# Two graph attention layers on eight cores: early own masks, work moved between engines at both ends, and two loads issued sooner

### Which function is being tuned?

```python
# x (8192, 64), adj (8192, 8192) of 0 and 1, sparse
def layer_0(h, adj, a):
    e = h @ a[:64] + (h @ a[64:]).T
    e = where(e > 0, e, 0.2 * e)
    att = softmax(where(adj > 0, e, -9e15), axis=1)
    return relu(att @ h)

def layer_1(x, adj, W, a):
    h = x @ W
    e = leaky_relu((h @ a[:64, 0])[:, None] + (h @ a[64:, 0])[None, :], 0.01)
    att = softmax(where(adj > 0, e, -1e12), axis=1)
    return elu(att @ h)

x = layernorm(x + layer_0(x, adj, a0))
x = layernorm(x + layer_1(x, adj, W, a1))
```

### What was edited?

GpSimd issues load 1 ahead of the products of v and load 2 just before them, where both stood behind them. Masks of the first two own steps of the last pass are made ahead of those of the last four rows steps (ORDER). In the last unit, ScalarE squares the rows for the variance and makes the casts of the plus parts that VectorE made; the exponentials of the unit before come earlier (LAST_PLACES), and the last projection stands right behind its transposition on TensorE. The plus matmuls of the last two steps no longer wait for the minus parts, and run step by step. The sum over h's last four blocks goes from TensorE to GpSimd, as does one addition at the end. A mean for nodes without neighbours is now a predicated copy, in all units, where it was a product and an addition. The last inverse root starts from ScalarE's root instead of an integer guess and a step on the cube.

```diff
+EARLY_OWN = 2
+ORDER = [*range(FINAL - AHEAD), *range(FINAL, FINAL + EARLY_OWN), *range(FINAL - AHEAD, FINAL),
+         *range(FINAL + EARLY_OWN, len(STEPS))]
+PLACE = {t: place for place, t in enumerate(ORDER)}
...
-LAST_PLACES = {**SHORT, "keep_h_2": 10, "exps": 13, "products": 11, "split_1": 12, "split_2": 12}
+LAST_PLACES = dict(scale=1, alone=1, divide=1, centre=1, variance=2, guess=2, cube=2, square=2, transpose=2,
+                   keep_xt=4, project=4, keep_h=6, project_2=6, keep_h_2=6, exps=11, products=8, split_1=8)
...
-OWN_SCALE = (8, 9)
+OWN_SCALE = (5, 7)
... GpSimd
             load(0)
             pool.wait_ge(a_loaded, 16)
             multiply_u(0, GB)
+            load(1)
 
             pool.wait_ge(x_loaded[-1], 16)
+            load(2)
             pool.tensor_tensor(product_v[:, V_POOL:BLOCKS, :], x_sb[:, V_POOL:BLOCKS, :],
                                a_row[:, 1, :].unsqueeze(1).to_broadcast([P, BLOCKS - V_POOL, F]), ALU.mult)\
                 .then_inc(v_products, 1)
-            for n in range(1, 4):
-                load(n)
+            load(3)
             multiply_u(U_CUTS[0], U_CUTS[1])
...
+            pair = tmp[:, 0:2, :]
+            pool.wait_ge(half_summed, 1)
+            pool.wait_ge(h_copied, 2 * GROUPS)
+            pool.tensor_tensor(pair, h1[:, HALF:HALF + 2, :], h1[:, HALF + 2:GB, :], ALU.add).then_inc(pair_summed, 1)
...
+            pool.wait_ge(plus_scaled, 1)
+            pool.tensor_tensor(num[:, :, :], num[:, :, :], sums_1[:, 0, :, :], ALU.add).then_inc(sums_added, 1)
... TensorE
+                visits = [(i, t) for i in range(len(pieces)) for t in steps]
+                if steps[-1] == len(STEPS) - 1:
+                    visits = [(i, t) for t in steps for i in range(2)] + [(i, t) for i in range(2, 4) for t in steps]
...
-                rest = [] if layer == 0 else [h1[:, b, :] for b in range(HALF, GB)]
...
                     transpose(LAST_UNIT)
-                if t == FINAL + GROUP_STEPS:
                     project(LAST_UNIT, 1)
-                if t == len(STEPS) - 3:
+                if t == len(STEPS) - 2:
 
                     pe.wait_ge(h_copied, 2 * GROUPS)
                     sum_nodes(1)
... ScalarE
-            for t, (n, kind, g, s) in enumerate(STEPS[:FINAL + AHEAD]):
+            for t in ORDER[:FINAL + AHEAD]:
...
             for t in range(FINAL + AHEAD, FINAL + AHEAD + HALF // SB):
                 sign(t)
+            bs, plus = in_group(LAST_UNIT), plus_1[:, parts_of_unit(LAST_UNIT), :, :]
+            act.wait_ge(rows_ready, LAST_UNIT + 1)
+            nc.scalar.activation(tmp[:, bs, 0:F], x_sb[:, of_unit(LAST_UNIT), :], ACT.Square).then_inc(squared, 1)
             act.wait_ge(xt_made, LAST_UNIT + 1)
             nc.scalar.copy(xt1[:, HALF // 2:, :].rearrange("p m n -> p (m n)"), acc[:, OTHER, BANK // 2:])\
                 .then_inc(xt_copied, 1)
+            t = FINAL + AHEAD + HALF // SB
+            sign(t, range(SB // 2))
             group_exps(LAST_UNIT)
+            sign(t, range(SB // 2, SB))
+            act.wait_ge(last_product, 1)
+            nc.scalar.copy(plus[:, :, 0, :], stage[:, 0, bs, :]).then_inc(last_plus, 1)
...
             nc.scalar.activation(elu_exp, tmp[:, :, 0:F], ACT.Exp).then_inc(elu_out, 1)
+            nc.scalar.activation(warm[:, :], ones[:, 0:1], ACT.Sqrt)
+            act.wait_ge(root_in, 1)
+            nc.scalar.activation(small[:, 3, :], small[:, 2, :], ACT.Sqrt).then_inc(root_out, 1)
... VectorE, mean_if_alone
-                link(tt(tmp[:, bs, :], wide(sums[layer][:, :], FE, 1, blocks), wide(flags[:, bs], FE, blocks=blocks),
-                        ALU.mult))
-                link(tt(to[:, bs, :], to[:, bs, :], tmp[:, bs, :], ALU.add))
+                link(nc.vector.copy_predicated(to[:, bs, :], wide(flags[:, bs].bitcast(INT32), FE, blocks=blocks),
+                                               wide(sums[layer][:, :], FE, 1, blocks)))
... VectorE, behind the last rows step
+            make_plus(FINAL - AHEAD - 1)
+            for t in range(FINAL, FINAL + EARLY_OWN):
+                make_minus(t)
+                make_plus(t)
+            for t in range(FINAL - AHEAD, FINAL):
+                make_minus(t)
+                make_plus(t)
...
-            link(tt(num, num, sums_1[:, 0, :, :], ALU.add))
...
-            variance(y, whole)
-            inverse_root(*rows_root(whole))
+            link(tt(o, y, y, ALU.mult))
+            link(nc.vector.reduce_sum(small[:, 0, :], o, AX.X))
+            ts(small[:, 2, :], small[:, 0, :], 1.0 / F, EPS, ALU.mult, ALU.add).then_inc(root_in, 1)
+            dve.wait_ge(root_in, 1)
+            dve.wait_ge(root_out, 1)
+            link(nc.vector.reciprocal(small[:, 3, :], small[:, 3, :]))
+            square_error(small[:, 3, :], small[:, 2, :], small[:, 4, :])
```

More of the change, by code:

```diff
@@ L140 @@
             project_2=PROJECT_2, keep_h_2=KEEP_H_2, exps=EXPS, products=PRODUCTS, split_1=SPLIT_1, split_2=SPLIT_2)
-SHORT = dict(scale=1, alone=2, divide=3, centre=4, variance=5, guess=5, cube=6, square=6, transpose=6,
-             keep_xt=7, project=8, keep_h=9, project_2=10, keep_h_2=11, exps=15, products=13, split_1=14, split_2=15)
-LAST_PLACES = {**SHORT, "keep_h_2": 10, "exps": 13, "products": 11, "split_1": 12, "split_2": 12}
+SHORT = dict(scale=1, alone=2, divide=3, centre=4, variance=5, guess=5, cube=6, square=6, transpose=5,
+             keep_xt=7, project=7, keep_h=9, project_2=9, keep_h_2=11, exps=15, products=13, split_1=14, split_2=15)
+LAST_PLACES = dict(scale=1, alone=1, divide=1, centre=1, variance=2, guess=2, cube=2, square=2, transpose=2,
+                   keep_xt=4, project=4, keep_h=6, project_2=6, keep_h_2=6, exps=11, products=8, split_1=8)
 def places(u):
@@ L257, in build @@
         minus_product, minus_high, minus_parts_made = sem("minus_product"), sem("minus_high"), sem("minus_parts_made")
+        last_product, last_plus, last_rest = sem("last_product"), sem("last_plus"), sem("last_rest")
+        half_summed, pair_summed = sem("half_summed"), sem("pair_summed")
+        plus_scaled, sums_added = sem("plus_scaled"), sem("sums_added")
+        squared, root_in, root_out = sem("squared"), sem("root_in"), sem("root_out")
         elu_in, elu_out, out_ready = sem("elu_in"), sem("elu_out"), sem("out_ready")
@@ L492, in _ @@
             blocks, bs = parts_of_unit(LAST_UNIT), in_group(LAST_UNIT)
+            pair = tmp[:, 0:2, :]
+            pool.wait_ge(half_summed, 1)
+            pool.wait_ge(h_copied, 2 * GROUPS)
+            pool.tensor_tensor(pair, h1[:, HALF:HALF + 2, :], h1[:, HALF + 2:GB, :], ALU.add).then_inc(pair_summed, 1)
+            pool.wait_ge(pair_summed, 1)
+            pool.tensor_tensor(pair[:, 0, :], pair[:, 0, :], pair[:, 1, :], ALU.add).then_inc(pair_summed, 1)
+            pool.wait_ge(pair_summed, 2)
+            pool.tensor_tensor(sum_parts[1][:, :], sum_parts[1][:, :], pair[:, 0, :], ALU.add).then_inc(sum_in, 1)
             pool.wait_ge(lifted, LAST_UNIT + 1)
@@ L541, in step @@
                 pe.wait_ge(parts_ready, 2 * GROUPS + own_unit(g, s) + 1 if kind == "own" else 2 * (s * wide_by // GB + 1))
-                if kind == "own":
-                    pe.wait_ge(minus_parts_made, own_unit(g, s) + 1)
                 if steps[0] == 0:
@@ L547, in step @@
                 before = 0 if kind == "own" else UNITS[g][1]
-                for i, (which, block, blocks, bank, per_bank) in enumerate(PASS_PIECES[n]):
-                    parts, cols = (plus, minus)[which], PARTS[which] * FE
[L550 to L575, removed]
@@ new lines, in step @@
+                pieces = PASS_PIECES[n]
+                visits = [(i, t) for i in range(len(pieces)) for t in steps]
+                if steps[-1] == len(STEPS) - 1:
+                    visits = [(i, t) for t in steps for i in range(2)] + [(i, t) for i in range(2, 4) for t in steps]
+                for i, t in visits:
+                    which, block, blocks, bank, per_bank = pieces[i]
+                    parts, cols = (plus, minus)[which], PARTS[which] * FE
+                    if t == steps[0]:
+                        if t == FIRST[n] and n > 0:
+                            pe.wait_ge(acc_free, emptied_before(n, i))
+                        if kind == "own" and which == 1:
+                            pe.wait_ge(minus_parts_made, own_unit(g, s) + 1)
+                    if i == 0:
+                        pe.wait_ge(masks_ready, PLACE[t] + 1)
+                    first = STEPS[t][3] * wide_by
+                    if kind == "own":
+                        first += OWN_SETS[g][0] % OWN_GROUPS * GB
+                    masks = rows_view(t, (plus_slot, minus_slot)[which](t)).bitcast(FP8)
+                    for b in range(blocks):
+                        place = b % per_bank * cols
+                        column = (block + b - before) * P
+                        for j in range(wide_by):
+                            ins = nc.tensor.matmul(
```

(77 more changed lines are left out.)

### Where does the old version spend its time?

How to read it: one execution, slowest core, us unless ns; L and a number is a source line. 1 busy time by engine, 2 the same in 40 slices (tenths; PEclk the granted TensorE clock), 3 DMA queues, 4 the chain that set the end, 5 groups by cost and what they waited for, 6 DMA issues and landing times.

```text
span 856.6 us, 21828 instructions; the slowest of 8 cores (846.9 to 856.6 us)
## 1 busy us (share of the span) xinstructions
PE 728.7 (85%) x9391; PEld 697.5 (81%) x9391; DVE 633.8 (74%) x1117; ACT 658.2 (77%) x717; POOL 155.2 (18%) x211
## 2 busy tenths in 40 slices
PE   1697977987978889999888769999999979899992
PEld 0587976887877879899878769999998978899882
DVE  4999766657576576976775466795889567989797
ACT  2877766877777779888787767989998876998960
POOL 3865301002011120110210020110201020021000
PEclk9799999999999999999999999999999999999996
DMA  6999999999999999999999999999999999999600
GB/s 129 74 86 87 89 87 88 89 87 87 84 86 89 85 89 88 86 88 87 86 86 86 86 87 87 77 82 87 88 88 88 89 88 87 85 86 87 67 2 12
DMA packets 20543, 70.99 MB, mean 83 GB/s; under 512 B 3552, under 2 KB 3680, under 8 KB 20320
## 3 DMA queue, kind: packets, MB, share of 16 engines
q0 software_dynamic: 18432, 67.12, 93.0%
q1 hardware_dynamic: 1792, 2.43, 0.9%
q10 hardware_dynamic: 224, 0.07, 0.0%
HBM read 270.66 MB, written 0.26 MB: 316 GB/s over the span
## 4 chain that ended last, share of the span: by engine, by line
DMA 45%; PE 26%; DVE 19%; issue 5%; ACT 2%; POOL 1%; SPq 0%; DVEq 0%; POOLq 0%
DMA adj_sb<-adj_t 40%; PE acc L566 25%; DVE plus_sb L823 4%; DMA own_adj<-adj_t 3%; DVE minus_sb L816 2%; DVE stage L864 2%; DMA x_sb<-x_rows 2%; DVE stage L881 1%; ACT minus_sb L711 1%; DVE plus L993 1%; ACT adj_sb L711 1%; DVE stage L878 1%; POOL stage L321 1%; DVE sums L871 1%; DVE w_pair L1093 1%
## 5 line engine op out<-in xcount | busy, mean ns | idle before, releaser
L711 ACT ACTIVATE minus_sb<-u_rows,uv 128x1024 int8<-128x1024 f32 (+1 forms) x576 | 562.7, 1044 | 102.7 <-PE acc L566 90.5
L566 PE MATMUL acc<-plus,plus_sb 128*128 128x195 bf16 x4480 | 439.2, 251 | 91.5 <-DVE plus_sb L823 88.1
L566 PEld LDWEIGHTS acc<-plus,plus_sb 128*128 128x128 fp8e4 x4480 | 385.3, 99 | 117.2 <-issue 111.3
L566 PE MATMUL acc<-minus,minus_sb 128*128 128x130 f16 x4544 | 312.7, 221 | 0.0
L566 PEld LDWEIGHTS acc<-minus,minus_sb 128*128 128x128 fp8e4 x4544 | 286.3, 98 | 0.6
L816 DVE TENSOR_TENSOR minus_sb<-minus_sb,adj_sb 128x1024 int16<-128x1024 int16 x224 | 162.6, 728 | 138.3 <-DMA adj_sb<-adj_t 126.9
L823 DVE TENSOR_TENSOR plus_sb<-adj_sb,minus_sb 128x1024 int16<-128x1024 int16 x224 | 158.0, 707 | 15.8 <-PE acc L566 15.8
L399 POOL DMA_DIRECT2D adj_sb<-adj_t x112 | 57.9, 518 | 592.0 <-DVE plus_sb L823 574.7
L711 ACT ACTIVATE minus_sb<-u_rows,other_uv 128x1024 int8<-128x1024 f32 x48 | 51.7, 1141 | 11.6 <-PE acc L566 10.9
L816 DVE TENSOR_TENSOR minus_sb<-minus_sb,own_adj 128x1024 int16<-128x1024 int16 x60 | 45.3, 761 | 14.9 <-DMA own_adj<-adj_t 10.9
L823 DVE TENSOR_TENSOR plus_sb<-own_adj,minus_sb 128x1024 int16<-128x1024 int16 x56 | 39.2, 699 | 9.7 <-PE acc L566 9.6
(11 more groups left out here) (165 smaller groups left out, 382.1 us busy)
## 6 DMA issues: line engine op xcount, KB each, us to landing
adj_sb<-adj_t POOLq DMA_DIRECT2D x112, 512.0 KB, 28.3
own_adj<-adj_t POOLq DMA_DIRECT2D x16, 512.0 KB, 27.0
x_sb<-x_rows SPq DMA_DIRECT2D x1, 1024.0 KB, 14.8
x_sb<-x_rows SPq DMA_DIRECT2D x1, 768.0 KB, 8.6
x_sb<-x_rows SPq DMA_DIRECT2D x1, 256.0 KB, 4.3
out<-stage SPq DMA_DIRECT2D x1, 256.0 KB, 3.0
a_row<-a_row ACTq DMA_DIRECT2D x1, 64.0 KB, 5.1
w_ext<-w SPq DMA_DIRECT2D x2, 16.0 KB, 12.8
```

The lines of the kernel that those rows point to most:

```text
L566: ins = nc.tensor.matmul(acc[:, bank + b // per_bank, place:place + cols], masks[:, j, column:column + P], parts[:, first + j, :, :].rearr ...
L711: ins = nc.scalar.activation(rows_view(t, minus_slot(t))[:, j, :], row, ACT.Sign, bias=v)
```

### How fast was the old version?

| | before |
|---|---|
| median of 3 runs | 857.45 us (857.27 to 858.64) |
| the profiled execution | 858.38 us |
| its span, slowest core | 856.6 us (cores: 846.9 to 856.6) |
| PE busy | 728.7 us (85%) |
| ACT busy | 658.2 us (77%) |
| DVE busy | 633.8 us (74%) |
| POOL busy | 155.2 us (18%) |
| the chain that ended last | DMA 45%, PE 26%, DVE 19% |
| adjacency loads on GpSimd's queue | 67.12 MB, 93.0% of 16 engines' span |

### What did the forecast say?

The kernel was taken to run from load to load up to the last adjacency batch, then on TensorE, then VectorE. Terms 4.5 + 1.0 + 2.3 = 7.8 us off 857.45 gave about 849.7 us, range 845.5 to 854.0.

### What happened to the run time?

The kernel now needs 0.56% less time.

The changed kernel takes 852.75 us (median of 7 runs, 851.89 to 856.42) where the kernel before takes 858.11 us beside it; the ratio is 0.9944, 95% interval 0.9929 to 0.9960, that is 0.56% or 4.8 us (the medians stand 5.4 us apart). The profiled execution took 854.84 us, its slowest core a span of 853.0 us (cores: 846.6 to 853.0).

The account below looks back on a forecast made before the run.

Parts of the forecast that it names:

- the sum of 7.8 us: Whole kernel: 4.5 us at the start, 1.0 us in TensorE's tail and 2.3 us after TensorE, off 857.45 us.
- the largest term, 4.5 us for the start: Kernel start: earlier loads 1 and 2 fill most of 5.7 us DMA idle; less slower loads of x, 4.5 us gained.
- an earlier stream brings the steps forward: 100 to 300 us: VectorE waits 60.4 us for batches, so batches streamed sooner move the steps and what follows earlier.
- The strongest opposite case: Load 1 delays x's last part and the start 3 us, never caught up; last masks 3 us late; about 861 us; slower 0.05.
- The end behind the last masks: VectorE after TensorE: mean 0.7 us less, addition of sums 0.7 us to GpSimd, root 0.9 us less; 2.3 us.
- Ahead of it: TensorE's tail: bank wait 1.65 us and h's sums 1.06 us shrink; about 1 us of 2.7 us survives new waits.

### Why the time fell within the range although the start gave nothing

The forecast was 849.7 us with a range of 845.5 to 854.0; measured were 852.75 us, 0.56% (4.8 us) below the kernel before by the ratio. The direction and the range held, the sum of 7.8 us was too large. That the time lay within the range is in part luck: the largest term, 4.5 us for the start, gave nothing, and 1 to 2 us came from passes for which the forecast had no term.

**The main cause of the measured gain is the shorter stretch behind the last rows pass.** From ScalarE's last copy out of that pass to the end, all cores need 35.0 to 35.2 us instead of 37.6 to 38.5 us, that is 2.5 us less on seven cores and 3.4 us less on the slowest, of 4.8 us measured. With the loads put back behind GpSimd's products and all else of the change kept, the ratio was 0.9946 (0.9927 to 0.9965), the same gain as the whole change's 0.9944; with the new order of loads alone it was 0.9997 (0.9975 to 1.0020). With only the mean, the addition and the root at the very end changed it was 0.9981 (0.9968 to 0.9993), and with the rest of the change, without loads and end, 0.9987 (0.9977 to 0.9997).

**The start: 4.5 us forecast, nothing measured.** The step that failed is "an earlier stream brings the steps forward": the forecast had loads 1 and 2, issued ahead of GpSimd's products, fill a gap of 5.7 us in the DMA engines' work at 15 to 24 us, and set only slower loads of x against it. The stream did start earlier: the DMA engines' share of the first 24 us rose from 0.62 to 0.86 on the slowest cores. x wasn't slowed by much, as its last part (1 MB) landed 15.0 us after its issue instead of 14.8 us. But the four small loads of w and w_t, behind x in SyncE's queue, now ran against full queues. w_t came at about 32 us instead of 19.6 us in the slowest cores' traces, TensorE stood still for 14.7 us on it (5.2 us before), and the matmuls behind it in program order, which had nothing to do with w_t, stood too. The first masks' matmul came 10 us late, GpSimd's products and the loads between them came late, and the DMA engines lost again at 48 to 96 us what they had won: 3.5 of 3.6 us in the mean of the cores, 4.1 of 5.8 us on the slowest. Two edits show that the late w_t ate the gain. With w_t sent ahead of w, so that it came at 18 to 24 us, the whole change took 850.98 us beside 854.60 us without that edit on the same chip, and the order of loads alone went from 0.9997 to 0.9978 (0.9968 to 0.9989), a step that the intervals don't resolve. With the wait for w_t moved behind TensorE's first step and the loads untouched, the ratio was 0.9917 (0.9890 to 0.9944) beside 0.9946 (0.9927 to 0.9965) for the kernel with its loads put back; the intervals meet, so the first edit carries the argument.

The strongest opposite case had the right shape: it said that load 1 holds the start back. It named the wrong victim (x's last part), a third of the delay (3 us instead of 10 us), and assumed that it never gets caught up. It was caught up to within 2 us by the second pass: the first pass wasn't bound by VectorE throughout, as each core's VectorE waited 7.7 to 10.9 us for loads there before the change and for none after it.

**The term for the start was also too large.** The 5.7 us gap stood in one core's DMA view, the slowest one's. Other cores of the same run had less of it, core 2 none:

```profile
core 2 of [0, 1, 2, 3, 4, 5, 6, 7], span 846.9 us
DMA  1499999999999999999999999999999999999999
```

With w_t in time the earlier loads were worth 1.9 us alone (857.05 us at a ratio of 0.9978) and sending w_t first brought the whole change 3.6 us, both less than 4.5 us.

**The end behind the last masks: 2.3 us forecast, 2.3 us in the trace.** From the end of the last mask to the last product it went from 15.3 to 13.0 us: one operation of 0.7 us less for the mean, one addition beside the next reduction, and 2.02 us of root down to 1.15 us (from 847.83 to 848.98). Alone, these three edits shortened the stretch by 1.9 us, since VectorE then had to wait 0.33 us for TensorE's sums, and gave 0.9981 (0.9968 to 0.9993).

**Ahead of it: 1.0 us forecast, 0.3 us on seven cores.** The forecast took 1.0 us off the end because TensorE's last pass would end that much sooner. TensorE's wait for the banks that VectorE empties (1.65 us on the slowest core, 0.91 us on the others, behind the pass's first eight matmuls) vanished as expected, the sums of h left TensorE, and the new waits for the projection (0.46 us) and the split (0.58 us) came as expected. TensorE's last pass ended 1.0 us earlier on seven cores (1.7 us from the one execution's slowest core to the other's). But VectorE, whose operations follow each other without a gap from the last mask on, bound the end: its last mask ended only 0.3 us earlier, 18.0 us after ScalarE's copy instead of 18.3 us (19.0 us on core 6). With the three edits at the very end and the loads put back and the rest of the change kept, the stretch was 0.2 us shorter. So the step that missed is that TensorE's time passes on to the end. The two terms also meet: TensorE's earlier end is worth 0.4 us more once VectorE's end is short enough to wait for it (13.4 us from the last mask to the last product with the three edits alone, 13.0 us with the whole change). On seven cores the end so gave 2.5 us and on the slowest 3.4 us, beside 3.3 us forecast. The stretch varies where it is old: in two more traces with the old end, those of the earlier loads without and with w_t first, it took 36.6 to 38.4 us, so core 6's 3.4 us are one execution's figure.

**What stays open.** Timed, the change without its loads gave 0.54% (0.35 to 0.73%), its two halves 0.19% and 0.13%, while the traces show 2.5 us or 0.29% behind the last rows pass. Averaged over all cores and executions, the spans of the kernel with the loads put back are 4.1 us shorter than before, and 2.7 us of it lie in that stretch (37.8 to 35.1 us in the mean of the cores). So some 1 to 2 us lie in the passes ahead of it. There each unit's mean takes one operation less and places moved; no run took that apart, and the intervals of the ratios barely resolve it.

### What carries over to other kernels?

Before a large transfer is issued earlier, list the small loads that are in flight then and what waits for each in program order: here 0.5 MB sent 9 us sooner delayed a matmul on a load of 16 KB by 12 us, and through it the first pass. Send the small load that is needed first ahead of its neighbours, or put the instruction that waits for it behind those that don't need it; either gave back about 3 us. And read a gap on all cores before it is priced, and where one engine ends sooner, ask which engine bounds the end: here 1.0 us of TensorE was worth 0.3 us.

### What did the runs show of the hardware?

A queue of small loads gets little beside a full queue of large ones. From 17 to 31 us of the changed kernel's slowest core the DMA view counts:

```profile
q0 software_dynamic: 322, 1.17, 100.3%
q1 hardware_dynamic: 85, 0.02, 1.0%
```

(packets, MB, share of 16 engines). 85 small packets, 5.3 for each of the 16 engines, needed these 14 us, though their own work is 1.0% of the engines' time; 3.8 packets of the batches passed for each. The Trainium skill, page "DMA: Bandwidth & Descriptors", section "Queues, rings and completion order", has each engine go round its queues, one packet of several descriptors at a time. The trace agrees in that the small queue moved on beside the full one, at 3.8 of the profile's large packets for each small one; where one turn ends it doesn't show. The delay also depends on what stands in front in the small queue: with w_t ahead of w, the matmul that needs it started at 22.1 us instead of 30.6 us, in the mean of the cores.

A predicated copy of 128 x 520 took 0.75 us and a product of the same shape 0.70 us, so it pays where it stands for two operations, as it did here. The way from VectorE to ScalarE's root and back cost 0.35 us (from the end of VectorE's operation at 847.79 us to its reciprocal at 848.14 us). The table of the root had been loaded while VectorE worked:

```profile
843.92 1.28 ACT L823 ACT_TABLE_LOAD   x1
```

The Trainium skill, page "ScalarE: Activation LUTs", section "What ACT_TABLE_LOAD costs", gives about 1,283 ns for such a load, and the trace agrees with 1.28 us.
